# Residual adjacency product with layer norm on 8 cores: unit 0 normalised behind the last cast, part of h loaded transposed late

### What is the reference?

```python
# x, h: (8192, 128) float32; adj: (8192, 8192) float32
y = x + (1.0 - 0.1) * (adj @ x) + 0.1 * h
m = y.mean(axis=-1, keepdims=True)
v = y.var(axis=-1, keepdims=True)
out = (y - m) / sqrt(v + 1e-5)
```

### Which lines change?

The normalising of unit 0 (four chunks, ACT) stands behind the last cast instead of ahead of pieces 42 and 43. For unit 1 the first `last_t`, the turning, the statistics and the root each stand one piece earlier; its reciprocal steps and its shift stand behind DVE's last subtraction instead of ahead of piece 47's. Of h, the part for group 1's last two chunks (128 KB) is no longer loaded with the rest ahead of piece 7 but, transposed, behind piece 43; DVE scales it and adds it to the transposed sum (`add_h`) ahead of piece 46, and the bank for these chunks is opened with x alone.

```diff
-H_BEFORE = 7
+H_BEFORE, H_TURNED_AFTER = 7, HIGH + 3
...
-ROOT_AT = [LOW + 7, HIGH + 6]
-NORMALISE_AT = [LOW + 9, LOW + 10]
-VAR_AT = [LOW + 5, HIGH + 4]
-STD_AT = [LOW + 8, HIGH + 7]
-LAST_T_AT = HIGH + 2
-TURN_AT = [LOW + 4, HIGH + 3]
+ROOT_AT = [LOW + 7, HIGH + 5]
+VAR_AT = [LOW + 5, HIGH + 3]
+STD_AT = LOW + 8
+LAST_T_AT, ADD_H_AT = HIGH + 1, HIGH + 6
+TURN_AT = [LOW + 4, HIGH + 2]
...
-        residual = sbuf("residual", [P, G * C * F])
+        residual = sbuf("residual", [P, (C + PART) * F])
+        h_t = sbuf("h_t", [P, HALF])
+        with_h_t = sbuf("with_h_t", [P, HALF])
...
                 if load == ("adj", H_BEFORE - 1):
                     sp.dma_start(residual[:, :], h).then_inc(h_landed, 16)
+                if load == ("adj", H_TURNED_AFTER):
+                    sp.dma_start(h_t[:, :], h_turned).then_inc(h_t_landed, 16)
...
# ACT
-                    if i in NORMALISE_AT:
-                        at = NORMALISE_AT.index(i) * PART
-                        normalise(0, at, at + PART)
...
-            normalise(1, 0, PART)
+            normalise(0)
+            normalise(1)
...
# DVE
-                nc.vector.scalar_tensor_tensor(out=residual[:, :], in0=residual[:, :], scalar=ALPHA, in1=own[:, :],
+                nc.vector.scalar_tensor_tensor(out=residual[:, :], in0=residual[:, :], scalar=ALPHA,
+                                               in1=own[:, 0:(C + PART) * F],
...
+            def add_h():
+                dve.wait_ge(h_t_landed, 16)
+                dve.wait_ge(y_t_ready[1], 1)
+                nc.vector.scalar_tensor_tensor(out=with_h_t[:, :], in0=h_t[:, :], scalar=ALPHA / KEEP,
+                                               in1=y_t[:, 1, HALF:W], op0=ALU.mult,
+                                               op1=ALU.add).then_inc(with_h_t_ready, 1)
+
+            def make_second_last_t():
+                dve.wait_ge(with_h_t_ready, 1)
+                dve.wait_ge(piece_used, END_OF_HALF[1] + 1)
+                nc.vector.tensor_tensor(last_t[:, HALF:W], tail[1][:, 0:HALF], with_h_t[:, :],
                                         ALU.add).then_inc(last_t_ready, 1)
...
                     if i == LAST_T_AT:
-                        make_last_t(0)
+                        make_first_last_t()
+                    if i == ADD_H_AT:
+                        add_h()
                     for u in range(2):
                         if i == VAR_AT[u]:
                             make_unit_var(u)
-                        if i == STD_AT[u]:
-                            make_rstd(u)
-                            make_shift(u)
+                    if i == STD_AT:
+                        make_rstd(0)
+                        make_shift(0)
...
-            make_last_t(1)
+            make_rstd(1)
+            make_shift(1)
+            make_second_last_t()
...
# PE, lay_residual
                 for c in range(PART, C):
-                    nc.tensor.matmul(rows_of(1, c), lift[:, :], residual[:, (C + c) * F:(C + c + 1) * F],
+                    nc.tensor.matmul(rows_of(1, c), lift[:, :], own[:, (C + c) * F:(C + c + 1) * F],
                                      start=True, stop=False)
```

More of the change, by code:

```diff
@@ L117, with build @@
 COPY_AT = [LOW + 2, X_TO + 3]
-ROOT_AT = [LOW + 7, HIGH + 6]
-NORMALISE_AT = [LOW + 9, LOW + 10]
-VAR_AT = [LOW + 5, HIGH + 4]
-STD_AT = [LOW + 8, HIGH + 7]
-LAST_T_AT = HIGH + 2
-TURN_AT = [LOW + 4, HIGH + 3]
+ROOT_AT = [LOW + 7, HIGH + 5]
[3 more added lines that the diff above has]
+TURN_AT = [LOW + 4, HIGH + 2]
 UNITS = [(0, 0, C), (1, 0, PART), (1, PART, C)]
 VARS = [1, 1, PART]
-def build(nc, adj, x_own, x_late, h, out):
+def build(nc, adj, x_own, x_late, h, h_turned, out):
     fp32, fp32r = mybir.dt.float32, mybir.dt.float32r
@@ L179, in build @@
         h_landed = sem("h_landed")
+        h_t_landed = sem("h_t_landed")
         direct_landed = [sem(f"direct_landed_{n}") for n in range(len(DIRECTS))]
@@ L185, in build @@
         y_t_ready = [sem(f"y_t_ready_{g}") for g in range(G)]
+        with_h_t_ready = sem("with_h_t_ready")
         last_t_ready = sem("last_t_ready")
@@ L303, in make_half_std, with normalise @@
                                      scale=0.25, bias=eps_quarter[:, :]).then_inc(half_std_ready[u], 1)
-            def normalise(u, low, high):
-                g = UNITS[u][0]
+            def normalise(u):
+                g, low, high = UNITS[u]
                 act.wait_ge(shift_ready[u], 1)
@@ L311, in normalise @@
                                                 scale=rstd[:, g, c:c + 1], bias=shift[:, g, c:c + 1])
-                if high == UNITS[u][2]:
-                    last.then_inc(normed_by_act[u], 1)
+                last.then_inc(normed_by_act[u], 1)
             act.wait_ge(eps_ready, 1)
@@ L352, in make_residual, with make_first_last_t @@
                 dve.wait_ge(h_landed, 16)
-                nc.vector.scalar_tensor_tensor(out=residual[:, :], in0=residual[:, :], scalar=ALPHA, in1=own[:, :],
+                nc.vector.scalar_tensor_tensor(out=residual[:, :], in0=residual[:, :], scalar=ALPHA,
+                                               in1=own[:, 0:(C + PART) * F],
                                                op0=ALU.mult, op1=ALU.add).then_inc(residual_ready, 1)
-            def make_last_t(part):
-                half = slice(part * HALF, (part + 1) * HALF)
+            def make_first_last_t():
                 dve.wait_ge(y_t_ready[1], 1)
-                dve.wait_ge(piece_used, END_OF_HALF[part] + 1)
-                nc.vector.tensor_tensor(last_t[:, half], tail[part][:, 0:HALF], y_t[:, 1, half],
+                dve.wait_ge(piece_used, END_OF_HALF[0] + 1)
+                nc.vector.tensor_tensor(last_t[:, 0:HALF], tail[0][:, 0:HALF], y_t[:, 1, 0:HALF],
+                                        ALU.add).then_inc(last_t_ready, 1)
+            def add_h():
[8 more added lines that the diff above has]
+                nc.vector.tensor_tensor(last_t[:, HALF:W], tail[1][:, 0:HALF], with_h_t[:, :],
                                         ALU.add).then_inc(last_t_ready, 1)
@@ L598 @@
             "x_late": np.ascontiguousarray(x_blocks[:, LATE_FROM:].reshape(P, -1)),
-            "h": np.ascontiguousarray(h_blocks[core].transpose(1, 0, 2).reshape(P, -1)),
+            "h": np.ascontiguousarray(h_blocks[core].transpose(1, 0, 2).reshape(P, -1)[:, :(C + PART) * F]),
+            "h_turned": np.ascontiguousarray(h_blocks[core, 1].reshape(P, C, F)[:, PART:].transpose(2, 1, 0).reshape(F, HALF)),
         })
```

### What does the profiler show before the change?

How to read it: one execution, slowest core, us unless ns; L and a number is a source line. 1 busy time by engine, 2 the same in 40 slices (tenths; PEclk the granted TensorE clock), 3 DMA queues, 4 the chain that set the end, 5 groups by cost and what they waited for, 6 DMA issues and landing times.

```text
span 130.2 us, 1357 instructions; the slowest of 8 cores (128.9 to 130.2 us)
## 1 busy us (share of the span) xinstructions
PE 103.3 (79%) x488; PEld 83.7 (64%) x488; DVE 89.2 (69%) x90; ACT 75.4 (58%) x69; POOL 1.1 (1%) x9
## 2 busy tenths in 40 slices
PE   0049499859366999989687939999999999999860
PEld 0035378546245788767465627888888889989850
DVE  0233495249356999948877849649998459988862
ACT  4160845191639488469546484399765397678321
POOL 3000000000000000000000000000000000000000
PEclk9999999999997699999999995999999999999999
DMA  2999999999999999999999999999999999994011
GB/s 93 206 309 367 357 320 340 324 344 334 342 342 340 325 356 331 317 351 348 334 343 337 334 350 336 320 335 318 359 325 309 341 357 301 325 316 167 1 45 40
DMA packets 8790, 38.88 MB, mean 299 GB/s; under 512 B 976, under 2 KB 1744, under 8 KB 6608
## 3 DMA queue, kind: packets, MB, share of 16 engines
q1 hardware_dynamic: 8784, 38.80, 89.7%
HBM read 38.27 MB, written 0.52 MB: 298 GB/s over the span
## 4 chain that ended last, share of the span: by engine, by line
DMA 52%; PE 20%; ACT 13%; DVE 9%; issue 3%; SPq 1%; DVEq 0%; ACTq 0%
DMA raw<-adj 52%; PE acc L483 18%; ACT head L335 12%; DVE rest L428 6%; PE rows L534 1%; SPq L257 1%; ACT normed L310 1%; DVE stats L365 1%; DVE rstd L399 0%; DVE std L394 0%; DVE ratio L389 0%; DVE mean_var L370 0%; ACT normed L345 0%; PE tail L483 0%; DVE centered L446 0%
## 5 line engine op out<-in xcount | busy, mean ns | idle before, releaser
L428 DVE TENSOR_TENSOR rest<-raw,head 128x1024 fp32r<-128x1024 f32 (+4 forms) x48 | 76.8, 1633 | 32.2 <-ACT head L335 26.2
L335 ACT CAST head<-raw 128x1024 fp32r<-128x1024 f32 (+4 forms) x48 | 64.9, 1380 | 38.5 <-DMA raw<-adj 21.3
L483 PE MATMUL acc<-head 128*128 128x512 f32 x56 | 16.7, 421 | 11.7 <-ACT head L335 11.5
L483 PEld LDWEIGHTS acc<-head 128*128 128x128 f32 x56 | 9.7, 188 | 17.3 <-ACT head L335 15.8
L483 PE MATMUL acc<-head,rest 128*128 128x512 f32 x56 | 19.1, 424 | 0.0
L483 PE MATMUL acc<-rest,head 128*128 128x512 f32 x56 | 18.7, 416 | 0.0
L483 PE MATMUL acc<-head,own_head 128*128 128x512 f32 x16 | 7.4, 558 | 10.1 <-ACT head L335 10.1
L483 PE MATMUL tail<-head,late_head 128*128 128x256 f32 x52 | 13.4, 289 | 0.3 <-ACT head L335 0.2
L483 PEld LDWEIGHTS acc<-rest,head 128*128 128x128 f32 x56 | 11.6, 208 | 2.7
L483 PEld LDWEIGHTS acc<-head,rest 128*128 128x128 f32 x56 | 11.5, 205 | 2.7
L483 PE MATMUL tail<-head,late_rest 128*128 128x256 f32 x52 | 13.1, 282 | 0.0
(11 more groups left out here) (55 smaller groups left out, 55.6 us busy)
## 6 DMA issues: line engine op xcount, KB each, us to landing
raw<-adj SPq DMA_DIRECT2D x14, 1152.0 KB, 17.7
raw<-adj SPq DMA_DIRECT2D x28, 512.0 KB, 19.1
raw<-adj SPq DMA_DIRECT2D x3, 1024.0 KB, 12.6
raw<-x_late SPq DMA_DIRECT2D x3, 512.0 KB, 16.5
own<-x_own SPq DMA_DIRECT2D x2, 256.0 KB, 6.7
residual<-h SPq DMA_DIRECT2D x1, 512.0 KB, 21.5
last_x<-x_late SPq DMA_DIRECT2D x1, 256.0 KB, 18.7
raw<-adj SPq DMA_DIRECT2D x1, 256.0 KB, 19.3
```

What stands on the lines that cost most here:

```text
L335: nc.scalar.copy(head_of(load), raw_of(load)).then_inc(head_ready, 1)
L428: nc.vector.tensor_tensor(rest_of(load), raw_of(load), head_of(load).bitcast(fp32), ALU.subtract).then_inc(rest_ready, 1)
L483: last = nc.tensor.matmul(bank, x_part(i, first + j), ring[:, at + cols.start:at + cols.stop], start=opens, stop=closes and ends)
```

### How fast was the old version?

| | |
|---|---|
| median of two runs | 132.81 us (132.66 to 132.97) |
| profiled execution, its own time | 132.14 us |
| its span, slowest core (all cores) | 130.2 us (128.9 to 130.2) |
| busy: PE / DVE / ACT | 103.3 / 89.2 / 75.4 us |
| DMA over the span | 38.88 MB, mean 299 GB/s |
| chain of waits: DMA / PE / ACT / DVE | 52% / 20% / 13% / 9% |
| DVE, subtractions (L428) | 76.8 us in 48 |
| ACT, casts (L335) | 64.9 us in 48 |

### Faster or slower?

Change in run time: -1.1%.

| | before | after |
|---|---|---|
| median | 132.9 us (10 runs, 132.32 to 134.29) | 131.53 us (11 runs, 130.9 to 133.46) |
| ratio | | 0.9892 (0.986 to 0.9925) |
| the same kernel measured a second time | 132.38 us | 131.66 us, ratio 0.9941 (0.991 to 0.9973) |
| profiled execution, its own time | 132.14 us | 131.43 us |
| its span, slowest core (all cores) | 130.2 us (128.9 to 130.2) | 129.7 us (127.4 to 129.7) |

Faster, by 1.1% in the first measurement and 0.6% in the second, 1.4 and 0.7 us by the medians; the two intervals just overlap, at 0.991 to 0.9925. The ratios leave out the few executions in the chip's slower state, so they differ a little from the ratios of the medians. In the profiled executions the median core copied `acc` 0.3 us earlier (102.4 us instead of 102.7 us) and took 0.5 us less from there to the second `last_t`.

What follows compares the result with a forecast made beforehand. Behind 110 us a three-engine pipeline was taken to bound the kernel, PE almost without a gap, DVE nearly as full. Terms -0.39 - 0.2 - 0.2 + 0.3 + 0.1, about -0.4 us, gave 132.4 us, range 131.6 to 133.3.

Steps and rivals of the forecast that it cites:

- the worth of PE's waits: PE behind 110 us: waits for casts and for the last subtraction shrink, 0.2 us won at each.
- 0.2 us for the casts: Unit 0's normalising leaves the middle of ACT's casts; PE waited only a few tenths for them, 0.2 us won.
- 0.2 us for the last subtraction: Unit 1's five steps leave the place ahead of it, add_h enters; PE regains about half its 0.43 us wait.
- The largest booked term, h: 128 KB of h move from early to late transfer; pieces between land earlier, nearly all of 0.39 us stays won.
- The 0.3 us of loss: At the end, 0.9 us of steps stand between last subtraction and last_t; PE's direct matmuls hide part, 0.3 us lost.
- DVE's new wait: Earlier first last_t makes DVE stand about 1.2 us for PE's low half; most hides, 0.1 us lost.
- The way to slower: DVE limits behind 113 us; its wait, add_h and the steps land on the end: 133.9 us; slower given 0.02.

### Why the prediction missed

The forecast was 132.4 us, 0.4 us below before, with a range from 131.6 to 133.3 us; measured were 131.53 us, just below the range, and 131.66 us in a second measurement. The direction was right, the size too small. The step that failed is the worth of PE's waits: the forecast booked 0.2 us for the casts and 0.2 us for the last subtraction, where the waits that went were 0.9 us in the median core. The largest booked term, h, brought nothing that the runs resolve.

**The main cause, under-sized: the normalising of unit 0 among the casts.** The forecast said that PE was waiting only a few tenths for these casts, and booked 0.2 us. Moved alone in the kernel before, the normalising brought 0.5 us (132.08 us, ratio 0.9961, 0.993 to 0.9993). Put back alone in the kernel after it took all of the gain, 132.68 us, ratio 1.0008, which is 0.9 us against the 0.9941 of after's second measurement. The mistake was to read PE's idle time in the slowest core alone. That core copied `acc` last of all (104.0 us, the median core 102.7 us), so PE came late to the cast behind the first half of the normalising and found it nearly done. On the seven other cores PE stood 0.46 to 0.85 us for it. The first row is of the slowest core, where the row ahead ends at 116.36 us and 0.14 us lie between, the second of core 1:

```profile
116.50 0.39 PE L483 MATMUL tail<-head,late_head 128*128 128x256 f32 x1
...
115.11 0.39 PE L483 MATMUL tail<-head,late_head 128*128 128x256 f32 x1 [0.53 <-ACT head L335]
```

Behind 108 us PE stood 0.9 us for casts and subtractions in the median core before, and 0.1 us with the normalising moved alone. The stretch from the copy of `acc` to the second `last_t` became 0.9 us shorter by that move, 19.6 us instead of 20.5 us. That the time fell by 0.5 us and not by 0.9 us fits the metric, which is the slowest core, and there late transfers hide a part; this was not tested. ACT's idle time for transfers behind 108 us rose from 1.6 us to 3.0 us with the normalising moved, and is 3.4 us in the kernel after: the casts follow the transfers again. It does not tell the time by itself, as it was 3.3 us in a kernel that had lost the gain.

**Not as booked: unit 1's small steps and add_h.** The forecast booked 0.2 us won by PE at the last subtraction, because the steps leave the place ahead of it and only add_h enters, and 0.3 us lost because `last_t` stands behind 0.9 us of steps. The wait did shrink: PE's last multiplication started 0.70 us behind the one ahead of it before and 0.35 us after, in the median core. But with only the normalising moved, and the steps still ahead of the subtraction, it was 0.37 us too, since the casts then came earlier to DVE. So no gain there can be put down to moving the steps and adding add_h together. With the steps alone put back ahead of the last subtraction, add_h staying, the distance was 1.30 us and the kernel took 132.34 us, ratio 0.9993, against 0.9941 for after on the same chip: the move is worth 0.7 us in this kernel, because it makes room for add_h. The 0.3 us of loss were 0.1 us: from the start of the direct work to the start of ACT's last instruction the median core took 4.02 us instead of 3.93 us, as the steps run while PE does its last multiplication (0.36 us) and the direct ones (0.9 us), which need no `last_t`.

**Right in size, but cancelled: h.** The forecast took its largest term, 0.39 us, from 128 KB that leave the early stream. The earlier landing is there: the copy of `acc` started 0.3 us earlier in the median core, at 102.1 to 102.6 us in the four traces of kernels that load part of h late and at 102.7 to 103.3 us in the four of kernels that load it early. But with all of h early, no add_h, and everything else as after, the kernel took 131.78 us, ratio 0.994 (0.9908 to 0.9973), equal to after's second measurement, and the stretch behind the copy was 0.4 us shorter (19.7 us instead of 20.1 us). Some 0.2 us of that stand at PE's last multiplication, 0.15 us behind the one ahead instead of 0.35 us. So add_h, 0.42 us on DVE, takes back about what the landing gives. The forecast set add_h against the small steps and so did not see that it cancels h's gain. A gain of some tenths of a microsecond, or a loss, is not excluded by these intervals.

**Held: DVE's new wait.** The forecast read that DVE would stand 1.2 us for the low half's sum and that most of it would hide. It stood 0.54 us in the slowest core, and it did not show in PE. It mattered where normalising was put back behind it: in the slowest core unit 0's shift then came 1.45 us later than before (115.95 us instead of 114.50 us; 0.8 us later in the median core), ACT stood 2.84 us for it, and PE 1.59 us for the cast. So with the normalising among the casts the earlier first `last_t` does harm; that it helps without it was not shown.

**Ruled out: the store.** Unit 0's 256 KB store also moved, from among the last loads to behind them. With only this store held back in the kernel before, the time was 132.62 us, ratio 1.0012 (0.9985 to 1.0038).

**The way to slower, not met.** The forecast gave 133.9 us for the case that DVE's new wait, add_h and the steps all land on the end. Its own terms, 1.2 us, 0.42 us and 0.9 us less 0.39 us, added to the 132.8 us of before, give 134.9 us. The kernel came nowhere near either.

The parts do not add. Two different single reversals each cost all of the gain, since each makes one queue late enough to set the end alone: ACT's with the normalising back (PE idle 1.6 us in the median core), DVE's with the steps back (0.9 us). What the steps' move would bring without add_h and without the earlier `last_t` was not tried; between 0.9961 (normalising moved alone) and 0.994 (the whole without h's part) the intervals overlap.

The Trainium skill, Perfetto Trace Analysis, section Optimization Strategy, advises, for the engine that one optimises, to find the gaps and what blocks it. The trace agrees: PE's gaps behind 108 us, 0.9 us in the median core, were at the late cast and at the last subtraction, and they went with the normalising moved. Read in the slowest core alone, they led to the right instructions but to half of their worth. The same page's section Identifying the Most-Contended Engine says to optimise the engine of highest occupancy first, and counts weight loads for PE; among the three compute engines that was DVE here (69%, PE's weight loads 64%, ACT 58%), and the order of the queue of ACT, the least busy, was what brought the most. The busy shares did not point to it; the waits did.

### What carries over to other kernels?

Work that nobody waits for (here the normalising of a finished unit) does not belong in the queue of an engine that feeds a pipeline. To judge what its move is worth, read the consumer's gaps in all cores: the slowest core may be the one whose late transfers hide them. When one small step is moved ahead or behind, write down for each queue what it now waits for in order; a step that waits for another engine passes that wait to everything behind it. Undo each part of a combined change alone, since a part of no worth (h here) may look like the largest term, and one that pays only together with another (the steps with add_h) may look like a gain of its own.

### What did the hardware show?

A 256 KB store issued among the last loads, when the DMA engines moved about 300 GB/s (114 to 118 us, slowest core), cost nothing that the runs resolve (1.0012, 0.9985 to 1.0038), although at 336 GB/s it is an estimated 0.78 us of transfer. The store itself was the one that waited: it landed 3.8 us behind its issue there, and 2.0 us behind it on the same core where it was held back. Behind 113.5 us ACT waited for a transfer on one core of eight (0.46 us), so the last pieces had mostly landed before they were asked for. Two measurements of one kernel against the same kernel before came out at 0.9892 and 0.9941, so a difference of half a per cent between runs of different chips or calls is not yet one.
